# Embedding tower: table 0 loaded and rounded in two halves, on the queue of ACT

### What does this kernel compute?

```python
e = jnp.stack([tbl_f[ids[:, f]] for f in range(32)], axis=1)   # 512 x 32 x 128
dot = jnp.einsum('bnd,bmd->bnm', e, e)
z = dot[:, iu, ju]                                             # 496 pairs, iu < ju
h = jnp.concatenate([z, dense_ctx], axis=1)                    # 512 x 512
h = jnp.maximum(h @ W_top1 + b_top1, 0.0)
h = jnp.maximum(h @ W_top2 + b_top2, 0.0)
y = h @ W_top3
```

### What was edited?

Table 0 leaves SP's queue. ACT issues it as two transfers of four chunks (256 KB) each, right behind the row numbers and ahead of its own first activation. ACT casts each half when it has landed; PE's first four high products wait for the first half alone. DVE's low part of table 0 waits for both, as before. The warm-up has 10 matmuls instead of 11.

```diff
+HALF_CHUNKS = HOT_CHUNKS // 2
+TABLE_0_HALVES = (slice(0, HALF_CHUNKS), slice(HALF_CHUNKS, HOT_CHUNKS))
...
-WARM_UP = 11
+WARM_UP = 10
...
             load_ids(0)
-            load_table(0)
             load_ids(1)
             for i in range(1, WHOLES):
                 load_table(i)
...
             act.dma_start(numbers_sb[:], row_numbers).then_inc(numbers_in, 16)
+            for part, arrived in zip(TABLE_0_HALVES, (half_in, table_in[0])):
+                act.dma_start(whole[0][:, part, :], hot_tables[0, :, part, :]).then_inc(arrived, 16)
             act.wait_ge(zero_ready, 1)
...
+            def round_high_0():
+                act.wait_ge(half_in, 16)
+                nc.scalar.copy(high[0][:, TABLE_0_HALVES[0], :], whole[0][:, TABLE_0_HALVES[0], :]
+                               ).then_inc(high_begun, 1)
+                act.wait_ge(table_in[0], 16)
+                nc.scalar.copy(high[0][:, TABLE_0_HALVES[1], :], whole[0][:, TABLE_0_HALVES[1], :]
+                               ).then_inc(high_ready, 1)
...
+            round_high_0()
             act.wait_ge(numbers_in, 16)
-            round_high(0)
             compare_last(0)
...
                     for t, i in enumerate(tables):
-                        if c == 0:
+                        if i == 0 and c < HALF_CHUNKS:
+                            pe.wait_ge(high_begun, 1)
+                        elif c == 0:
                             pe.wait_ge(high_ready, i + 1)
                         product(high, t, c, c == 0, False)
```

More of the change, by code:

```diff
@@ L154, in build_tower @@
         n_weights = 3
+        half_in = sem("half_in")
         table_in = [sem(f"table_in{i}") for i in range(WHOLES)]
         hot_id_in = [sem(f"hot_id_in{w}") for w in range(2)]
+        high_begun = sem("high_begun")
         high_ready = sem("high_ready")
```

### What does the profiler show before the change?

The page is one execution under the profiler, slowest core; times in us unless marked ns, Lnnn a source line. Parts: engine busy times, 40 slices in busy tenths (PEclk is TensorE's granted clock), DMA queues, the critical chain, the costliest instruction groups (busy, mean ns, idle before and its releaser), DMA issues.

```text
span 124.3 us, 3788 instructions
## 1 busy us (share of the span) xinstructions
PE 114.2 (92%) x1614; PEld 96.7 (78%) x1614; DVE 81.6 (66%) x152; ACT 74.9 (60%) x140; POOL 77.2 (62%) x78
## 2 busy tenths in 40 slices
PE   5939998999999999999999889999999989977993
PEld 5927856778888888888878669988898869875991
DVE  0176979999999979977646999368604733253001
ACT  4074995695978979796424956367606833355041
POOL 2788888878788878887887878787878750000000
PEclk9995999999999999999999999999999999999999
DMA  3999976895979692589411222122212230000000
GB/s 65 269 385 392 309 215 253 236 364 177 374 174 337 195 314 103 123 332 366 122 54 50 67 59 73 49 67 65 69 42 67 54 79 5 0 5 21 0 5 1
DMA packets 7394, 18.45 MB, mean 148 GB/s; under 512 B 2113, under 2 KB 3265, under 8 KB 7250
## 3 DMA queue, kind: packets, MB, share of 16 engines
q1 hardware_dynamic: 4754, 13.45, 31.6%
q0 software_dynamic: 2304, 4.72, 13.8%
q10 hardware_dynamic: 320, 0.04, 0.2%
HBM read 17.94 MB, written 0.00 MB: 144 GB/s over the span
## 4 chain that ended last, share of the span: by engine, by line
PE 81%; ACT 5%; DVE 5%; DMA 4%; issue 2%; SPq 1%; DVEq 0%; ACTq 0%
PE hidden_ps L491 22%; PE gram_ps L491 20%; PE hidden_ps L540 14%; PE gram_ps L529 11%; PE turned L474 5%; PE turned L540 4%; DMA whole<-hot_tables_dram 4%; PE hidden_ps L564 3%; DVE pairs L284 2%; ACT pairs L284 2%; ACT h L410 1%; PE gram_ps L605 1%; DVE one_hot L299 1%; PE hidden_ps L571 1%; DVE low L307 1%
## 5 line engine op out<-in xcount | busy, mean ns | idle before, releaser
L260 POOL DMA_INDIRECT rows<-table_dram,row_idx x72 | 76.6, 1063 | 23.5 <-issue 20.7
L299 DVE TENSOR_SCALAR one_hot<-hot_id,numbers_sb 128x1024 fp32r<-128x1024 int32 (+1 forms) x56 | 35.8, 691 | 6.1 <-DMA hot_id<-hot_ids_dram 2.7
L284 DVE COPY pairs<-gram_ps 32x128 f32<-32x128 f32 (+1 forms) x64 | 18.3, 287 | 9.1 <-PE gram_ps L529 7.9
L284 ACT COPY pairs<-gram_ps 32x128 f32<-32x128 f32 (+1 forms) x64 | 16.1, 252 | 10.9 <-PE gram_ps L529 9.9
L358 ACT CAST high<-whole 128x1024 fp32r<-128x1024 f32 x14 | 14.2, 1049 | 13.2 <-DMA whole<-hot_tables_dram 6.2
L307 DVE TENSOR_TENSOR low<-whole,high 128x1024 fp32r<-128x1024 f32 x14 | 16.9, 1217 | 2.2 <-ACT high L358 2.2
L491 PE MATMUL hidden_ps<-one_hot,high 128*128 128x512 f32 x49 | 16.1, 408 | 1.9 <-ACT high L358 1.9
L540 PE MATMUL hidden_ps<-pairs,w_sb 128*128 128x128 f32 x144 | 17.1, 278 | 0.4 <-issue 0.3
L540 PEld LDWEIGHTS hidden_ps<-pairs,w_sb 128*128 128x128 f32 x144 | 16.4, 192 | 1.1 <-issue 1.1
L273 DVE COPY emb_t<-turned 128x384 f32<-128x384 f32 x14 | 10.6, 831 | 10.1 <-PE turned L474 10.0
L529 PE MATMUL gram_ps<-emb_t 128*32 128x32 f32 x1024 | 14.8, 199 | 2.3 <-ACT emb_t L273 0.9
(11 more groups left out here) (40 smaller groups left out, 98.6 us busy)
## 6 DMA issues: line engine op xcount, KB each, us to landing
whole<-hot_tables_dram SPq DMA_DIRECT2D x14, 512.0 KB, 5.5
hot_id<-hot_ids_dram SPq DMA_DIRECT2D x6, 512.0 KB, 4.6
w_sb<-w_dram SPq DMA_DIRECT2D x1, 1536.0 KB, 9.0
rows<-table_dram,row_idx POOLq DMA_INDIRECT x72, 3.7
hot_id<-hot_ids_dram SPq DMA_DIRECT2D x2, 256.0 KB, 4.7
w_sb<-w_dram SPq DMA_DIRECT2D x1, 512.0 KB, 10.6
pairs<-pairs SPq DMA_DIRECT2D x16, 16.0 KB
ids_firsts_sb<-ids_firsts_dram SPq DMA_DIRECT2D x1, 72.0 KB, 2.0
```

The costliest lines, as they stand in the source:

```text
L260: pool.indirect_dma_start(rows[:, place * GATHERS + k, :], None, table, bass.IndirectOffsetOnAxis(row_idx[:, u * GATHERS + k:u * GATHERS + ...
L284: last = copy(dst[:, :, s, :], src[:, 0:c1, :, q])
L299: nc.vector.tensor_scalar(one_hot[k % ONE_HOTS][:].rearrange("p t s -> p (t s)")[:, 0:n], hot_id[j % 2][:, 0:n], numbers_sb[:, c:c + 1], N ...
```

### How fast was the old version?

| what | value |
|---|---|
| median of 3 runs | 126.0 us (125.67 to 126.19) |
| the profiled execution | 126.13 us, its span 124.3 us |
| PE busy | 114.2 us (92%) |
| DVE busy | 81.6 us (66%) |
| ACT busy | 74.9 us (60%) |
| chain that ended last | PE 81%, ACT 5%, DVE 5%, DMA 4% |

### Faster or slower?

Change in run time: +1.9%.

The changed kernel takes 128.29 us (median of 4 runs, 128.09 to 129.21) beside 126.09 for the kernel before; the ratio is 1.0187, interval 1.0124 to 1.0249. Run once more beside the later experiments it took 127.93 us beside 126.53, ratio 1.0118 (1.0067 to 1.0170). The sign is clear; the two intervals together span 0.7 to 2.5 per cent. Medians are over all runs of a kernel, while ratios and intervals leave out the slow runs, those over 1.5 per cent above the kernel's fastest. The profiled execution took 128.09 us, its span is 126.2 us (before: 124.3).

What follows compares the result with a forecast made beforehand. The start was taken as a waiting chain through table 0, its rounding and the low part. Low part 0.4 to 0.9 us earlier, plus up to 0.2 from the clock, limited by DVE: about 0.8 off 126.0, so 125.2 us, range 124.2 to 126.1.

Steps and rivals of the forecast that it cites:

- the landing of the second half: Table 0's second half, sharing the DMA engines with indices, ids and further tables, was expected at 6.7 to 7.2 us, not 7.01.
- The way to the other side in the prediction: Two queues share engines evenly, ids come late, second half lands near 7.9, low part 0.4 us late: 126.4 us; slower 0.08.
- Half the cast: ACT's cast of one half of table 0 was taken as 1.05 / 2 = 0.53 us.
- the high products early: PE could begin table 0's four high products near 6.6 us instead of 8.29, but that alone is off the path.
- The clock term: At PE's start, shorter idle stretches; if the clock stays up, the first used buffer comes another 0.2 us sooner.
- the chain through table 0, the cast and the low part: Start of the kernel: table 0's transfer 5.33 us, ACT's rounding 1.05, DVE's low part 1.23, then PE's low products about 9.55.
- DVE's next compare follows PE's first low product: PE's first low product frees a one-hot buffer and DVE compares on at 10.35; 0.4 to 0.9 us earlier was expected.
- what happens here reaches the end: DVE nearly always busy until PE takes over, PE without idle time from 30 to 60 us, so the start's saving should last.

### Why was the prediction wrong?

The forecast was 125.2 us, faster by 0.8; the kernel became slower: 128.29 us beside 126.09 in the first timing, 127.93 beside 126.53 in the second.

**The main cause: the second half of table 0 landed at 8.87 us instead of the 7.01 of the whole table before.** On ACT's queue it shared the 16 DMA engines with SP's queue, which after the ids of duo 0 went straight on to the ids of duo 1 and tables 1 to 3. With the halves put back on SP's queue, between the ids of duo 0 and of duo 1, and nothing else altered, the second half landed at 6.94 us and the kernel took 125.84 us beside 126.42, by the ratio 0.7 per cent less than the kernel before. With the halves left on ACT's queue but SP waiting for them before it issued anything later, the second half landed at 6.47; that kernel took 127.42 us, as tables 1 and 2 then came late.

**The step that failed** was the landing of the second half, put at 6.7 to 7.2 us. I knew of the sharing and took it to cost next to nothing. The cast waits for sixteen increments of the transfer's semaphore. Eleven of them did come from 6.71 to 7.41 us, near the forecast, but the last five only from 8.13 to 8.87; in two more profiles with these transfers the last five came from 7.87 to 8.67. From 5.5 to 6.5 us the two queues moved 72 and 70 packets, but 0.27 and 0.13 MB, as a half has rows of 2 KB and most of SP's had 4 KB by then. The Trainium skill, "DMA: Bandwidth & Descriptors", section "Queues, rings and completion order", says that a DMA engine serves its queues in turn, one packet at a time, and puts a packet at some 9 to 17 descriptors. The equal counts agree with the turns; the packets counted here are single rows of 2 or 4 KB. With table 0 whole on ACT's queue, so in packets of 4 KB, all of it landed at about 6.5 us, and the ids of duo 0, in packets of 2 KB, came later: DVE began to compare at 6.86 instead of 5.76. There one transfer also took the place of two, so that packet size is the likely reason for the slow half and not an isolated one; and why five of its increments came so far behind the other eleven is not shown.

**The loss had been named, and priced too low.** The way to the other side in the prediction was this sharing, with a landing near 7.9 us, the low part 0.4 us late and 126.4 us in all. By the 2.04 us measured below from landing to low products, 7.9 would indeed give 9.94 instead of 9.55; it was the landing that was put too early. That rival assumed equal shares of the engines; equal turns with packets of half the size are a smaller share of the bytes.

**Half the cast, and the high products early, came as forecast.** A half's cast took 0.62 us, forecast 0.53, and from the landing to the first of PE's low products it is now 2.04 us (10.91 − 8.87) instead of 2.54 (9.55 − 7.01). So of the 1.86 us that the landing lost, 0.50 came back, and PE's low products started 1.36 us late. With the landing restored, that same gain is what remained: 8.99 instead of 9.55, and 0.58 us in the medians. PE's first high product at 6.86 instead of 8.29 (6.6 forecast) was off the path, as said.

**The clock term had the wrong sign.** Shorter idle stretches were expected, worth 0.2 us if the clock stayed up; PE stood idle for 2.37 us in one piece, and the granted clock was 0.50 from about 9.0 to 15.8 us, before from about 9.4 to 12.9. From the low products to PE's first product for tables 3 and 4, from where PE runs without a pause, that adds 0.35 us (13.74 against 13.39), so of the 1.71 us by which PE gets there late in the two profiles 1.36 are the landing, less what the halves gave back, and 0.35 the clock. In another profile of the same kernel this stretch was no longer than before (13.18), as the clock fell later. In the times the parts are less sharp: with PE kept busy by spare products, so that the clock stays full, the changed kernel took 126.80 us and the kernel before 126.26, a difference of 0.7 per cent by their ratios; the changed kernel as it is took 127.93 us, 1.2 per cent over the kernel before. So the late landing is shown to be a loss by itself and to bring the longer idle time; how much of the measured 1.2 to 1.9 per cent the lower clock adds on top was not settled.

**What was read rightly:** the chain through table 0, the cast and the low part; that DVE's next compare follows PE's first low product; and that what happens here reaches the end. The 1.71 us by which PE reached tables 3 and 4 late stand beside 1.9 us in the spans (126.2 against 124.3).

### What carries over to other kernels?

A second queue was no second lane here. Moving a transfer to it takes the transfer out of the order in which the first queue would have served it, and sets it against everything the first queue has still to give; in the two cases measured here, the halves against 4 KB rows and the ids against the whole table, the one with the smaller packets came late. The Trainium skill, "DMA: Bandwidth & Descriptors", section "Issuing engines are not separate DMA queues", says that transfers from several engines share the same DMA engines; the trace agrees, as from 6 to 7 us the engines moved 369 GB/s before and 382 after. So, in a start like this one, keep what the first work waits for ahead of the rest on one queue, and split it there: the split on the old queue gave 0.6 us, the split with another queue cost some 1.4 to 2.2.

### What did the runs show of the hardware that was not expected?

- Two executions of the same changed kernel, with idle times of 2.37 and 2.16 us ahead of the low products, had the clock fall at about 9.0 us in one and 11.9 in the other, and come back at 15.8 and 15.3. With SP issuing nothing beyond the ids of duo 0 until table 0 had landed, PE was idle for 2.15 us ahead of 13.99 us, longer than the 1.91 us of the kernel before, and no row at half clock followed: a weight load of 128x128 took 0.19 us there. In these profiles the length of one idle stretch alone did not tell what the clock did.
- In the profile with table 0 whole on ACT's queue the granted clock stands at 1.00 all through the start, yet weight loads from 11.2 to 13.4 us took 0.33 us, as they do at half clock elsewhere, instead of 0.19. The durations point to the lower clock where that column does not show it:

```profile
11.23 0.33 PEld L504 LDWEIGHTS hidden_ps<-one_hot,high 128*128 128x128 f32 x1
11.65 0.63 PE L504 MATMUL hidden_ps<-one_hot,high 128*128 128x512 f32 x1
...
11.00:12.00 1.00, 1.00 (x3) 0.79 (x3) 1.00 (x3) 0.53 (x2) 0.91 (x1) 1.00 1.07 397
```

Above are two rows of that kernel's timeline and one of its stretches (PE, PEld, DVE, ACT, POOL busy, granted clock, DMA share, GB/s).
